# One slot for both key tiles: the values' matmuls in two stretches a step where there were four

**Profile.** The page is one execution under the profiler, slowest core; times in us unless marked ns, Lnnn a source line. Parts: engine busy times, 40 slices in busy tenths (PEclk is TensorE's granted clock), DMA queues, the critical chain, the costliest instruction groups (busy, mean ns, idle before and its releaser), DMA issues.

```text
span 1069.6 us, 25244 instructions
## 1 busy us (share of the span) xinstructions
PE 985.5 (92%) x8241; PEld 615.7 (58%) x8241; DVE 840.0 (79%) x1963; ACT 719.1 (67%) x1566; POOL 422.7 (40%) x829
## 2 busy tenths in 40 slices
PE   5886689999999999999999999999999999999940
PEld 2443456666666666666666666666666666666520
DVE  7997387778888788777878778777788878878666
ACT  4266357777777777777777777777777777777755
POOL 7440344443344333444334333344334433343045
PEclk9899699999999999999999999999999999999975
DMA  7000497677766777767776677767776677667002
GB/s 203 15 0 1 141 277 202 198 206 204 201 202 199 205 203 200 200 199 209 201 203 200 199 208 203 199 198 203 208 202 200 199 203 206 197 201 206 12 1 78
DMA packets 226062, 186.89 MB, mean 175 GB/s; under 512 B 18298, under 2 KB 204302, under 8 KB 225934
## 3 DMA queue, kind: packets, MB, share of 16 engines
q1 hardware_dynamic: 221038, 184.10, 60.2%
q10 hardware_dynamic: 4896, 1.18, 0.5%
HBM read 93.87 MB, written 90.18 MB: 172 GB/s over the span
## 4 chain that ended last, share of the span: by engine, by line
PE 83%; DVE 2%; ACT 1%; POOL 1%; DMA 1%; issue 1%; SPq 0%; ACTq 0%; POOLq 0%
PE bank_c L703 20%; PE bank_a L678 19%; PE bank_b L690 16%; PE bank_j L725 4%; PE bank_j L655 4%; PE bank_j L657 4%; PE bank_j L665 4%; PE bank_j L660 4%; PE bank_j L732 4%; PE bank_j L729 2%; PE bank_j L713 1%; ACT node L187 1%; POOL nb_inv L172 1%; DVE na_stats L141 0%; DMA qs<-parts_scratch 0%
## 5 line engine op out<-in xcount | busy, mean ns | idle before, releaser
L778 ACT ACTIVATE probs<-bank_b 128x512 f32<-128x512 f32 x768 | 457.4, 597 | 244.9 <-PE bank_b L690 244.2
L838 DVE TENSOR_REDUCE neg_max<-bank_a 128x2 f32<-128x512 f32 x768 | 525.7, 686 | 122.3 <-PE bank_a L678 115.6
L678 PE MATMUL bank_a<-ks,qs 112*128 112x256 bf16 x1536 | 299.0, 276 | 6.7 <-DMA qs<-parts_scratch 4.2
L690 PE MATMUL bank_b<-qs,ks 115*128 115x256 bf16 x1536 | 294.4, 273 | 0.3 <-DMA qs<-max_rows 0.2
L703 PE MATMUL bank_c<-probs,values 128*32 128x256 f32 x3072 | 245.2, 391 | 0.2 <-ACT probs L778 0.2
L678 PEld LDWEIGHTS bank_a<-ks,qs 112*128 112x128 bf16 x1536 | 119.0, 98 | 194.9 <-DVE neg_max L838 119.6
L897 POOL TENSOR_TENSOR q_parts<-q_rest,zeros 128x256 bf16<-128x256 f32 x96 | 69.8, 727 | 272.6 <-DVE q_rest L852 272.5
L690 PEld LDWEIGHTS bank_b<-qs,ks 115*128 115x128 bf16 x1536 | 149.8, 98 | 23.1 <-ACT probs L778 2.8
L897 POOL TENSOR_TENSOR k_parts<-k_rest,zeros 128x256 bf16<-128x256 f32 x96 | 70.0, 729 | 200.1 <-DVE k_rest L849 200.1
L703 PEld LDWEIGHTS bank_c<-probs,values 128*32 128x32 f32 x3072 | 60.6, 108 | 85.6 <-issue 79.1
L849 DVE SCALAR_TENSOR_TENSOR k_rest<-bank_j,b_k,k_parts 128x256 f32<-128x256 f32 x96 | 46.4, 484 | 58.6 <-ACT k_parts L787 58.6
(11 more groups left out here) (140 smaller groups left out, 1108.0 us busy)
## 6 DMA issues: line engine op xcount, KB each, us to landing
ks<-parts_scratch SPq DMA_DIRECT2D x96, 448.0 KB, 4.0
qs<-parts_scratch SPq DMA_DIRECT2D x96, 448.0 KB, 3.8
parts_scratch<-k_parts SPq DMA_DIRECT2D x192, 192.0 KB, 2.4
parts_scratch<-q_parts SPq DMA_DIRECT2D x192, 192.0 KB, 2.4
parts_scratch<-k_parts SPq DMA_DIRECT2D x96, 64.0 KB, 2.1
parts_scratch<-q_parts SPq DMA_DIRECT2D x96, 64.0 KB, 2.1
x<-in_L_attn_u SPq DMA_DIRECT2D x8, 256.0 KB, 6.0
out<-node SPq DMA_DIRECT2D x8, 256.0 KB, 2.4
```

Source lines behind the costliest of these rows:

```text
L678: ins = nc.tensor.matmul(bank_a[h % 2][:, t * SEQ:(t + 1) * SEQ], q_[0:STACK, h, t * P:(t + 1) * P], k_[0:STACK, h, :], start=True, stop=True)
L690: ins = nc.tensor.matmul(bank_b[h % 2][:, t * SEQ:(t + 1) * SEQ], k_[:, h, t * P:(t + 1) * P], q_[:, h, :], start=True, stop=True)
L778: nc.scalar.activation(probs[:, h, :], bank_b[h % 2][:, :], ACT.Exp).then_inc(exp_done, 1)
L838: nc.vector.tensor_reduce(neg_max[u % 2][:, h * TILES:(h + 1) * TILES], bank_a[h % 2][:, :].rearrange("p (t k) -> p t k", t=TILES), axis=A ...
```

**Timings so far.**

- median of 3 runs: 1069.49 us (1069.06 to 1070.03)
- profiled execution: 1071.41 us, span 1069.6 us
- mean granted TensorE clock: 0.963
- busy: TensorE: 985.5 us, 92%
- busy: VectorE: 840.0 us, 79%
- busy: ScalarE: 719.1 us, 67%
- busy: GpSimd: 422.7 us, 40%
- chain that ended last, on TensorE: 83%
- of it: values L703 / scores L678 / shifted scores L690: 20% / 19% / 16%
- maxima, L838 on VectorE: 768 of 686 ns
- exponentials, L778 on ScalarE: 768 of 597 ns

**Reference program.**

```python
def _mha(q, k, v, wq, wk, wv, wo):
    B, S, d = q.shape
    dh = d // H
    qh = (q @ wq).reshape(B, S, H, dh)
    kh = (k @ wk).reshape(B, S, H, dh)
    vh = (v @ wv).reshape(B, S, H, dh)
    scores = jnp.einsum('bqhd,bkhd->bhqk', qh, kh) / jnp.sqrt(jnp.asarray(dh, q.dtype))
    attn = jax.nn.softmax(scores, axis=-1)
    ctx = jnp.einsum('bhqk,bkhd->bqhd', attn, vh).reshape(B, S, d)
    return ctx @ wo
nodes = {-1: inputs}
for c in range(NUM_NOD):
    ...
    q = ew[c, 0] * (nodes[in_q] @ We[eq] + be[eq])
    k = ew[c, 1] * (nodes[in_k] @ We[ek] + be[ek])
    v = ew[c, 2] * (nodes[in_v] @ We[ev] + be[ev])
    o = _mha(q, k, v, Wq[c], Wk[c], Wv[c], Wo[c])
    nodes[c] = act_w[c] * o + q
```

**Patch.** Both key tiles of a half are issued in one call, the first half's in slot 6 and the second half's in slot 2. Slots 1 and 5 keep only the projections k and qh. The waits ahead of the values and the signal behind them are those of before, once for a half.

```diff
-        def pe_values(pe, u, half, key_tiles):
-            if key_tiles[0] == 0:
-                if half == 0 and u >= 1:
-                    pe.wait_ge(ctx_drained, u)
-                pe.wait_ge(drained["v"], u + 1)
-                pe.wait_ge(exp_done, HEADS * u + HALF * (half + 1))
-            for t in key_tiles:
+        def pe_values(pe, u, half):
+            if half == 0 and u >= 1:
+                pe.wait_ge(ctx_drained, u)
+            pe.wait_ge(drained["v"], u + 1)
+            pe.wait_ge(exp_done, HEADS * u + HALF * (half + 1))
+            for t in range(TILES):
                 for j in range(HALF):
                     h = HALF * half + j
                     ins = nc.tensor.matmul(bank_c[32 * j:32 * j + 32, half * SEQ:(half + 1) * SEQ],
                                            values[u % SLOTS][:, t, h, :], probs[:, h, t * SEQ:(t + 1) * SEQ],
                                            start=(t == 0), stop=(t == TILES - 1), skip_group_check=True)
-            if key_tiles[-1] == TILES - 1:
-                ins.then_inc(pv_done, 1)
+            ins.then_inc(pv_done, 1)
...
-                if h == 1:
-                    if exists(p):
-                        pe_projection(pe, "k", s)
-                    if exists(e):
-                        pe_values(pe, e, 1, (0,))
+                if h == 1 and exists(p):
+                    pe_projection(pe, "k", s)
                 if h == 2:
                     if exists(m):
                         pe_shift_rows(pe, s)
                     if exists(e):
-                        pe_values(pe, e, 1, (1,))
+                        pe_values(pe, e, 1)
...
-                if h == 5:
-                    if exists(p):
-                        pe_projection(pe, "qh", s)
-                    if exists(b):
-                        pe_values(pe, b, 0, (0,))
+                if h == 5 and exists(p):
+                    pe_projection(pe, "qh", s)
                 if h == 6:
                     if exists(e):
                         pe_context(pe, "t2", s)
                     if exists(b):
-                        pe_values(pe, b, 0, (1,))
+                        pe_values(pe, b, 0)
```

**Forecast.** The prediction took TensorE to set the pace, busy 92% of the span. From 1069.5 us it took 46 us for joined stretches and added 7 us for stalls, giving about 1031 us, range 1017 to 1054.

**After the run.** Change in run time: -3.8%.

The changed kernel takes 1028.69 us (1027.92 to 1028.89) against 1069.28 us (1068.22 to 1070.03) for the kernel before, 0.9618 of its time with a 95% interval of 0.9604 to 0.9633. The profiled execution took 1028.5 us, with a span of 1026.7 us.

The account below looks back on a forecast made before the run.

Parts of the forecast that it names:

- two changes of array shape a step: TensorE, between 128-column weights and four 32-column strips: each removed change pair saves 0.09 us going in and 0.15 us going out.
- the free joint between the key tiles: TensorE's values: weight loads run ahead inside a stretch, so the second key tile follows the first without a gap.
- The 46 us: TensorE's values: each of 192 joined stretches saves up to 0.24 us, 46 us in all.
- The term of 7 us: Bunched fixed work, three slots of about 0.88 us twice per step: stalls cost 0.05 to 0.1 us a step.
- The case that the prediction named: ctx_n, ending 500.79, transposes 501.75: values leaving slot 5 take about 0.67 us of this, VectorE's backlog most of the rest.
- The prediction's strongest way to end slower: Second tile waits for first to drain; bunched slots stall TensorE 0.1 to 0.2 us a step: about 1080 us; slower 0.09.

**Why the prediction was right in time, and which of its terms was not.**

**The main cause: TensorE no longer pays for two changes of array shape a step.** Before, a float32 product of 256 columns was followed by the four 32-column strips 0.09 us late, and the stretch of strips took 0.58 us where its columns need 0.43, so that 0.24 us were paid on the way in and out of such a stretch. With both key tiles behind one another the stretch takes 1.01 us instead of twice 0.58, and one entry of 0.09 us is gone: a step fell from 9.23 to 8.74 us, 0.49 us, twice 0.24 within rounding. That was predicted, with its size, and so was the free joint between the key tiles, which the trace after shows: the second tile adds 0.43 us, and its weight loads run inside the stretch. When the joint alone was undone, with transposes put between the key tiles and every stretch in the slot of the changed kernel, the kernel took 1067.85 us, 0.9972 of the time before, and 0.43 of the 0.49 us a step were gone. When only the first half was joined, it took 0.9808 of the time before, half of the gain. The Trainium skill, page "TensorEngine Tiling (Array Packing)", section "Key Properties", says that changing the tiling mode drains TensorE while another tile of the same mode does not. The traces agree: in the kernel before, the weights of the scores behind a stretch of strips are loaded only with their matmul, after the loader stood idle for 0.41 us, where elsewhere they are loaded 0.1 us ahead, and from one key tile's strips to the next nothing is lost.

```profile
499.66 0.21 PEld L678 LDWEIGHTS bank_a<-ks,qs 112*128 112x128 bf16 x2
499.76 0.38 PE L678 MATMUL bank_a<-ks,qs 112*128 112x256 bf16 x2
...
501.30 0.11 PEld L678 LDWEIGHTS bank_a<-ks,qs 112*128 112x128 bf16 x2 [0.41 <-issue]
501.31 0.39 PE L678 MATMUL bank_a<-ks,qs 112*128 112x256 bf16 x2
```

**It was not that VectorE was waited for less.** The profile before puts 93.9 us of waits at the scores' weight loads down to VectorE's maxima (over 200 to 900 us), and after the change 30.9 us (over 200 to 860 us), which looks like the gain. With the maxima cut from 686 to 420 ns in the kernel before, the time was unchanged, ratio 0.9995 (0.998 to 1.001), and the same wait read 93.5 us. The loader waits there 0.41 us behind each stretch of strips, four times a step before and twice after, and the profile puts a part of these waits down to VectorE and the rest to nobody.

**The sum.** The prediction took off 46 us for 192 joined stretches, gave 7 us back for stalls, because slots without values now follow one another faster, and came to 1031 us; 1028.69 was measured, in the range. Both terms were off, to opposite sides, and that they cancel in part is luck. The 46 us were slightly too many: only the 89 full steps give 0.49 us each, 43.7 us, and the filling and emptying of the pipeline give next to none. The term of 7 us failed in its mechanism: in the full steps TensorE is busy for all of 778.1 us and waits for nobody. The case that the prediction named was ctx_n, the context that VectorE has divided by the softmax sums, and its transposes on TensorE: it was ready 0.96 us ahead of them and is now ready 0.29 us ahead. The 0.67 us between the two are the values moved out of slot 5, as the prediction had it; but VectorE has no backlog beyond that, as ctx_n ends 0.58 us behind the start of the projection qh before (500.21 to 500.79) and after (508.18 to 508.76). More stalls show only outside the full steps. The emptying took 31.6 against 30.8 us, and in it the scores waited three times for the maxima, 0.7 us, and the shifted scores once for an exponential, 0.3 us, where TensorE had waited for nobody. In the filling one wait for the transfer of the row maxima grew from 0.2 to 1.0 us, and that stretch took 15.0 against 15.1 us. In the profiled pair the gain is 42.9 us (1071.41 to 1028.5); between the medians it is 40.6 us, as the profiled execution of before was longer (1071.41 us) than the four timed ones (to 1070.03).

**The case for slower.** The prediction's strongest way to end slower, at about 1080 us, rested on the second key tile waiting for the first to drain, which did not happen, and on slots without values, close behind one another, stalling TensorE. The second does not happen in the change, but it can, in another chain and another place than the prediction looked: the transposes t2 in slot 6, ScalarE's copy ctx_nt of their product, which stands behind an exponential, and the output projection in slot 7, which waits for the copy. If slot 6 holds no values, the output projection starts 0.54 us late and takes 0.08 us more. With both joined stretches in slots 1 and 5 the kernel took 1093.64 us, 1.021 of the time before. With only the first half's moved, to slot 5, it took 1084.65 us and a step of 9.36 us; with only the second half's moved, to slot 1, 1036.14 us and 8.85 us. The change gained because it kept the values in slot 6, where their 1.01 us stand between t2 and the output projection. The prediction did not see that more than the whole gain hung on this choice.

**What to carry to other kernels.**

Where narrow strips and full-width matmuls alternate on a TensorE that is never idle, price the change of shape from the timeline, start to start, against the same columns of a full-width matmul, and put stretches of one shape together. Then choose the slot by the dependent chains: here the long stretch belonged between a producer on TensorE (t2) and the consumer that waits for another engine's copy of its product (the output projection). And test a wait in the profile by shortening the engine that it names before you believe it.

**What the runs showed of the hardware.**

- The transposes of the row maxima, with weights of 128 by 48, pay a way in too. In the kernel with the joined stretches in slots 1 and 6, where slot 2 holds no values, they start 0.32 us after the shifted scores at 508.79 (0.22 is the usual distance) and the scores follow 0.16 us later. Their 128 bfloat16 columns alone would take some 0.06 us, an estimate: a quarter of the 0.22 us that the shifted scores take for twice 256 such columns.

```profile
508.79 0.38 PE L690 MATMUL bank_b<-qs,ks 115*128 115x256 bf16 x2
509.11 0.24 PE L711 MATMUL bank_j<-ident,max_parts 128*48 128x128 bf16 x1
509.27 0.39 PE L678 MATMUL bank_a<-ks,qs 112*128 112x256 bf16 x2
```

  Next to the values the way in is paid once for both, and a step is 8.74 instead of 8.85 us: the projection k is followed after 0.44 us instead of 0.53. The 0.16 us are the same in front of the values (504.79 to 504.95 in the changed kernel), so that the 0.1 us in them above the estimate are a way out is not shown.
- A float32 matmul whose weights could not be loaded ahead holds TensorE longer: 0.51 us for the output projection behind its wait, 0.43 us elsewhere; 0.37 us for the transposes t2 between two stretches of strips, 0.31 us with strips only behind them.
